# First-layer residual taken from the resident bf16 input by SBUF to SBUF transfers, in place of an fp32 copy in DRAM

## Chip, cores and metric

One Trainium2 chip, eight cores. Each core runs the same program on its own 2048 of the 16384 tokens, and nothing is exchanged. The metric is the device time of the slowest core, in microseconds (us).

## What is computed

For x of shape 4 x 4096 x 4096 (16384 tokens of D = 4096 features):

```python
bm  = mask.reshape(128, 32, 128, 32).sum(axis=(1, 3)) > 0      # 32 x 32 blocks
w   = weight with the blocks where bm is False set to 0
x   = layernorm(x + x @ w.T + bias)                            # first layer
p   = softmax(x @ Wr.T); the two largest of 8, scaled to sum 1 # routing
x   = layernorm(x + x @ Wb.T + bias2
                  + 2 * sum over experts of p * ((x @ A.T) @ B.T))
```

The term `x +` in the first line of the layer is the residual that this change is about.

## The kernel before, in words

Everything is kept transposed: features on the partitions, tokens along the free dimension. The 2048 tokens of a core are four groups (`tc`) of TW = 512. The 4096 output features of a layer are KT = 32 tiles (`n`) of 128. A *unit* is one output tile for one token group: 32 matmuls (line 389) that add into one PSUM bank, one for each slice `kt` of the input features. Layer 1 (`ph` 0) is 128 units, layer 2 another 128. `UNITS` (make_units, line 39) writes their order out: in layer 1 tiles 0 to 3 for token group 0, then for groups 1, 2 and 3 (units 0 to 15), then tile by tile with the four groups inside (tiles 4 to 27, units 16 to 111), then tiles 28 to 31 group by group.

`X` holds the whole input of the core in bf16, 128 KB in each partition, for the four token groups one after another. Its feature order is not the natural one: partition p, slice `kt` holds feature 32p + kt. So `X` serves as the moving operand with weights in the same order, while the 128 features of an output tile n, 128n to 128n + 127, lie in only four partitions of `X`, 4n to 4n + 3, with 32 features in each, 512 tokens (1 KB) each, one behind the other: 32 KB in a row.

The residual is needed with output feature on the partition. Before the change it is a second copy of the input in DRAM, `xr` (line 77), fp32, in the natural order, and the sync engine (SP) loads a 128 x 512 fp32 piece of 256 KB for each unit of layer 1 (line 278) into one of NXR = 4 slots `xres` (line 113) in the tile `ovB`. It waits before unit i until unit i - 4 has been evicted (line 277, semaphore `s_evict`), so that up to four pieces are ahead.

Who does what in layer 1:

- GpSimd (POOL) issues the loads that convert fp32 or int32 to bf16: the mask of a tile in two halves (line 209, each waits until VectorE has reduced the half before it in that staging slot), its weights (line 217, into one of NW = 4 buffers `wt`, free once TensorE is through with tile n - 4), and at the start the 32 pieces of `X` (line 224). The order of the start is mask 0, weights 0, X group 0 (8 pieces), mask 1, weights 1, half of group 1, mask 2, weights 2, the other half, mask 3, weights 3, groups 2 and 3.
- VectorE (DVE) reduces a mask to block flags (line 434, `mask_tile`), multiplies the weights by them (line 445), and evicts each unit (line 467): PSUM plus bias plus `xres`, to a bf16 slot `stg`. Then it adds the unit to the running sums for the layer norm (lines 480 and 488). Its program is in order: eviction of unit 0 stands before the mask of tile 1, that of unit 1 before the mask of tile 2, and so on.
- ScalarE (ACT) squares the unit (line 686) and issues its spill to DRAM, `rdr` (line 689).
- TensorE (PE) may be four units ahead of the eviction (NB = 4 banks, line 384).
- SP also brings the finished first layer back from `rdr` into `X` (`reload`, line 263, eight transfers of 512 KB for each token group), once TensorE is through with the group. These stand in the same queue as the loads of the residual.
- Near the end of layer 1 VectorE normalises `X` (lines 516 and 520), and layer 2 starts. Its residual is read from `X` directly (line 471).

The transfers of SP run on hardware queue q1, those of ACT on q10, those of GpSimd on software queue q0, all of them over the same 16 DMA engines.

Of the kernel before, what the change touches and what calls it, by code (L numbers as in the profile page):

```python
# [9 lines left out]
F32 = mybir.dt.float32  # L10
# [8 lines left out]
KT = D // 128  # L19
T = 2048  # L20
TW = 512
NTC = T // TW
# [10 lines left out]
NXR = 4  # L33
NSQ = 2
NO = 4
GRP = 4
# [17 lines left out]
NO_OF = {u: i + 1 for i, u in enumerate(UNITS)}  # L54
# [14 lines left out]
def build_program():  # L69
# [3 lines left out]
    def dram_in(name, shape, dt=F32):  # L73
        return nc.dram_tensor(name, shape, dt, kind="ExternalInput").ap()

    xk = dram_in("xk", [NTC, 8, 128, 4 * TW])
    xr = dram_in("xr", [KT, NTC, 128, TW])
    mask = dram_in("mask", [KT, 128, 4096], I32)
    w0 = dram_in("w0", [KT, 128, KT * 128])
    wb = dram_in("wb", [KT, 128, WT * 128])  # L80
# [17 lines left out]
    with contextlib.ExitStack() as st:  # L98
# [7 lines left out]
        X = sbuf("X", [128, NTC * KT * TW], BF16)  # L106
        wt = [sbuf(f"wt{i}", [128, WT * 128], BF16) for i in range(NW)]
        ovA = sbuf("ovA", [128, 4096], BF16)
        ovB = sbuf("ovB", [128, 4096], BF16)
        mstg = [ovA[:, i * 2048:(i + 1) * 2048] for i in range(2)]  # L110
        at = ovA[:, :]
        ostg = [ovA[:, i * 1024:(i + 1) * 1024].bitcast(F32) for i in range(NO)]
        xres = [ovB[:, i * 1024:(i + 1) * 1024].bitcast(F32)
                for i in range(NXR)]
        g_t = ovB[:, 0:2048]
        wx = ovB[:, 2048:2560]
        wnx = ovB[:, 2560:3072]
# [33 lines left out]
        def xt(tc, kt):  # L151
            o = (tc * KT + kt) * TW
            return X[:, o:o + TW]

        def xpiece(tc, p):
            o = (tc * KT + 4 * p) * TW
            return X[:, o:o + 4 * TW]


        s_x = [[sem(f"s_x{tc}_{p}") for p in range(8)] for tc in range(NTC)]  # L160
# [3 lines left out]
        s_xres = [sem(f"s_xres{i}") for i in range(NXR)]  # L164
# [9 lines left out]
        s_unit = sem("s_unit")  # L174
        s_evict = sem("s_evict")
# [79 lines left out]
        @block.sync  # L255
        def _(sy):
            sy.dma_start(bat[:, :], ba).then_inc(s_const[0], 16)
            sy.dma_start(bft[:, :], bf_).then_inc(s_const[1], 16)
            sy.dma_start(ident[:, :], identc).then_inc(s_const[2], 16)
            sy.dma_start(onesf[:, :], onesc).then_inc(s_const[3], 16)  # L260
            sy.dma_start(sel[:, :], selc).then_inc(s_const[4], 16)

            def reload(tc):
                sy.wait_ge(s_unit, NO_OF[(0, KT - 1, tc)])
                for p in range(8):
                    for kt in range(4 * p, 4 * p + 4):
                        i = NO_OF[(0, kt, tc)] - 1
                        sy.wait_ge(s_spill[i % NST], 16 * (i // NST + 1))
                    sy.dma_start(
                        xpiece(tc, p).rearrange("p (k t) -> p k t", t=TW),  # L270
                        rdr[tc, 4 * p:4 * p + 4, :, :].transpose([1, 0, 2])
                    ).then_inc(s_r[tc][p], 16)

            for i in range(L1_UNITS):
                _ph, n, tc = UNITS[i]
                if i >= NXR:
                    sy.wait_ge(s_evict, i - NXR + 1)
                sy.dma_start(xres[i % NXR], xr[n, tc, :, :]
                             ).then_inc(s_xres[i % NXR], 16)
                for c in range(3):  # L280
                    if i + 1 - NXR == NO_OF[(0, KT - 1, c)]:
                        reload(c)
            reload(3)

            for k in range(64 + 64):
                if k < 64:
                    i = NO_OF[(1, k % KT, k // KT)] - 1
                    sy.wait_ge(s_spill[i % NST], 16 * (i // NST + 1))
                    if k >= NST:
                        sy.wait_ge(s_fin, k - NST + 1)  # L290
                    else:
                        sy.wait_ge(s_spill[k % NST], 16 * (L2A_END // NST))
                        sy.wait_ge(s_s1, L2A_END)
                        sy.wait_ge(s_sq, L2A_END)
                    sy.dma_start(stg[k % NST][:, :], udr[k // KT, k % KT, :, :]
                                 ).then_inc(s_urel[k % NST], 16)
                if k >= NST:
                    j = k - NST
                    sy.wait_ge(s_fin, j + 1)
                    sy.dma_start(out[j // KT, j % KT, :, :], ostg[j % NO]  # L300
                                 ).then_inc(s_out[j % NO], 16)
            for j in range(124, 128):
                sy.wait_ge(s_fin, j + 1)
                sy.dma_start(out[j // KT, j % KT, :, :], ostg[j % NO]
                             ).then_inc(s_out[j % NO], 16)
            for s in s_out:
                sy.wait_ge(s, 16 * 128 // NO)
# [113 lines left out]
        def _(v):  # L421
# [31 lines left out]
            def evict(i):  # L453
                ph, n, tc = UNITS[i]
                bank = pm[i % NB]
                v.wait_ge(s_unit, i + 1)
                if ph == 2:
                    dst = xt(tc - 2, n)
                else:
                    dst = stg[i % NST][:, :]  # L460
                    if i >= NST:
                        v.wait_ge(s_s1, i - NST + 1)
                        v.wait_ge(s_sq, i - NST + 1)
                        v.wait_ge(s_spill[i % NST], 16 * (i // NST))
                if ph == 0:
                    v.wait_ge(s_xres[i % NXR], 16 * (i // NXR + 1))
                    v.scalar_tensor_tensor(  # L467
                        dst, bank[:, :], bat[:, n:n + 1], xres[i % NXR],
                        ALU.add, ALU.add).then_inc(s_evict, 1)
                else:  # L470
                    v.scalar_tensor_tensor(  # L471
                        dst, bank[:, :], bft[:, n:n + 1], xt(tc, n),
                        ALU.add, ALU.add).then_inc(s_evict, 1)
                sl = slice(tc * TW, (tc + 1) * TW)
                v.wait_ge(s_evict, i + 1)
                v.wait_ge(s_s1, i)
                if n == 0:
                    v.tensor_copy(S1[:, sl], dst).then_inc(s_s1, 1)
                else:
                    v.tensor_tensor(S1[:, sl], S1[:, sl], dst,  # L480
                                    ALU.add).then_inc(s_s1, 1)
                v.wait_ge(s_sq, i + 1)
                v.wait_ge(s_s2, i)
                if n == 0:
                    v.tensor_copy(S2[:, sl], sq[i % NSQ][:, :]
                                  ).then_inc(s_s2, 1)
                else:
                    v.tensor_tensor(S2[:, sl], S2[:, sl], sq[i % NSQ][:, :],  # L488
                                    ALU.add).then_inc(s_s2, 1)
# [100 lines left out]
            for i, (ph, n, tc) in enumerate(UNITS):  # L590
# [3 lines left out]
                if ph > 0 and n == 0:  # L594
# [4 lines left out]
                    route(tc)  # L599
                    weigh(tc)  # L600
                evict(i)

                if no <= 4 * (KT - GRP) - 2 and no >= 14 and (no + 2) % 4 == 0 \
# [135 lines left out]
```

## Time and profile before

| | |
|---|---|
| three runs | 2100.10, 2101.98, 2127.93 us |
| median | 2101.98 us |
| the profiled execution | 2101.44 us |
| its span, first to last instruction of the slowest core | 2099.9 us |
| spans of the eight cores | 2095.2 to 2099.9 us |
| mean granted TensorE clock | 0.958 to 0.959 |
| first layer's last unit ends | about 1001 us into the span |

The span and the time of the same execution differ by 1.5 us, so the sum can be made on the span. "Idle before" in a row of a group is time that the engine waited just before its instructions, with the one that released it. The DMA share is the mean busy share of the core's 16 DMA engines.

### The profile page before, as it was taken

To read this page: it belongs to the slowest core of one execution; us is meant where nothing else is said; L and a number is where in the kernel's file an instruction comes from. 1 tells how busy PE (TensorE), PEld (TensorE's weight loads), DVE (VectorE), ACT (ScalarE), POOL (GpSimd) and SP (SyncE) were. 2 spreads that over 40 slices of the span, in tenths; PEclk is the share of its full clock that TensorE was granted. 3 is DMA by queue.
4 is the path that set the end of the run, shared out by engine and by line. 5 is a ranking of instruction groups with operands and counts; after the bars stand their busy time and mean duration, and the time that the engine had idled before them with its cause. 6 is when DMAs were issued, how large, how long until landed. Compare 5 with 4: busy or idle time off the path is not lost.

```text
span 2099.9 us, 24481 instructions; the slowest of 8 cores (2095.2 to 2099.9 us)
## 1 busy us (share of the span) xinstructions
PE 1871.5 (89%) x8656; PEld 842.8 (40%) x8656; DVE 1102.8 (53%) x1469; ACT 176.0 (8%) x281; POOL 107.5 (5%) x198
## 2 busy tenths in 40 slices
PE   2379999999999999989299999999999999999930
PEld 0134444444444444434144444444444444444410
DVE  1333555555555555658836883223236666432398
ACT  0000000000000000000000101000001010000100
POOL 1200000000000000100000000000000000000000
PEclk9889999999999999999699999999999999999965
DMA  9997666666666666966706444544527878644144
GB/s 163 175 185 142 133 132 141 134 140 140 126 127 132 131 133 132 186 174 159 212 11 123 99 93 90 103 93 89 102 55 163 193 159 189 140 83 77 27 155 165
DMA packets 119401, 273.39 MB, mean 130 GB/s; under 512 B 12400, under 2 KB 61808, under 8 KB 106864
## 3 DMA queue, kind: packets, MB, share of 16 engines
q0 software_dynamic: 27936, 154.22, 43.7%
q1 hardware_dynamic: 63696, 92.43, 14.0%
q10 hardware_dynamic: 27648, 25.18, 3.5%
q8 instruction: 70, 1.15, 0.2%
q14 instruction: 51, 0.42, 0.1%
HBM read 367.27 MB, written 58.72 MB: 203 GB/s over the span
## 4 chain that ended last, share of the span: by engine, by line
PE 82%; DVE 7%; DMA 7%; issue 3%; POOL 0%; ACT 0%; DVEq 0%; ACTq 0%; POOLq 0%
PE pm L389 79%; DMA wt<-w 3%; DVE ovA L582 2%; DMA X<-xk 2%; DMA ovA<-mask 2%; PE pm L399 1%; DVE X L520 1%; DVE tmp L516 1%; PE ph L337 1%; DVE bs L434 1%; DVE S L480 0%; DVE stg L467 0%; PE pstB L323 0%; PE pstA L321 0%; PE plog L343 0%
## 5 line engine op out<-in xcount | busy, mean ns | idle before, releaser
L389 PE MATMUL pm<-X,wt 128*128 128x512 bf16 x8192 | 1810.0, 381 | 97.0 <-DVE wt L445 58.4
L389 PEld LDWEIGHTS pm<-X,wt 128*128 128x128 bf16 x8192 | 803.4, 98 | 1081.1 <-issue 130.7
L467 DVE SCALAR_TENSOR_TENSOR stg<-pm,bat,ovB 128x512 bf16<-128x512 f32 x128 | 96.1, 751 | 385.7 <-PE pm L389 379.8
L686 ACT ACTIVATE sq<-stg 128x512 f32<-128x512 bf16 x192 | 121.0, 630 | 1342.9 <-DVE stg L467 941.7
L488 DVE TENSOR_TENSOR S<-S,sq 128x512 f32<-128x512 f32 x248 | 171.8, 693 | 24.5 <-issue 3.1
L471 DVE SCALAR_TENSOR_TENSOR stg<-pm,bft,X 128x512 bf16<-128x512 f32 x64 | 48.1, 751 | 206.7 <-PE pm L399 200.2
L434 DVE TENSOR_REDUCE bs<-ovA 128x2 f32<-128x2048 bf16 x64 | 143.4, 2278 | 18.4 <-DMA ovA<-mask 18.4
L480 DVE TENSOR_TENSOR S<-S,stg 128x512 f32<-128x512 f32 x186 | 128.8, 693 | 33.2 <-DVE stg L467 21.4
L471 DVE SCALAR_TENSOR_TENSOR X<-pm,bft,X 128x512 bf16<-128x512 f32 x64 | 48.1, 751 | 184.0 <-PE pm L399 184.0
L583 DVE TENSOR_TENSOR ovA<-ovA,nmr 128x512 f32<-128x512 f32 x128 | 88.7, 693 | 14.8 <-DVE ovA L582 1.8
L220 POOL DMA_DIRECT2D wt<-wb x64 | 33.8, 528 | 1018.5 <-PE pm L399 887.6
L520 DVE TENSOR_TENSOR X<-tmp,nmr 128x1024 bf16<-128x1024 f32 x64 | 78.4, 1225 | 6.7
L516 DVE TENSOR_TENSOR tmp<-X,rstd 128x1024 f32<-128x1024 bf16 x64 | 78.2, 1222 | 5.3 <-DVE X L520 2.5
L686 ACT ACTIVATE sq<-X 128x512 f32<-128x512 bf16 x64 | 40.3, 630 | 398.5 <-DVE X L471 398.5
L445 DVE TENSOR_SCALAR wt<-wt,q 128x1024 bf16<-128x1024 bf16 x128 | 54.4, 488 | 36.4 <-DMA wt<-w 32.2
L209 POOL DMA_DIRECT2D ovA<-mask x64 | 34.1, 533 | 730.8 <-DVE bs L434 729.9
L399 PE MATMUL pm<-ovB,wt 128*128 128x512 bf16 x128 | 48.5, 379 | 4.4 <-DVE ovB L567 4.4
L480 DVE TENSOR_TENSOR S<-S,X 128x512 f32<-128x512 f32 x62 | 42.9, 693 | 10.7 <-DVE X L471 10.7
L582 DVE TENSOR_TENSOR ovA<-X,rstd 128x512 f32<-128x512 bf16 x64 | 43.9, 687 | 0.2 <-DVE nmr L506 0.2
L582 DVE TENSOR_TENSOR ovA<-stg,rstd 128x512 f32<-128x512 bf16 x64 | 43.8, 685 | 0.0
L353 PE MATMUL pstA<-sel,lgT 128*128 128x8 f32 x32 | 4.7, 274 | 38.9 <-DVE lgT L529 38.9
L337 PE MATMUL ph<-X,ovA 128*128 128x512 bf16 x128 | 28.3, 379 | 0.0
(47 smaller groups left out, 174.4 us busy)
## 6 DMA issues: line engine op xcount, KB each, us to landing
wt<-wb POOLq DMA_DIRECT2D x64, 1056.0 KB, 9.1
ovA<-mask POOLq DMA_DIRECT2D x64, 512.0 KB, 8.7
wt<-w POOLq DMA_DIRECT2D x32, 1024.0 KB, 15.2
ovB<-xr SPq DMA_DIRECT2D x128, 256.0 KB, 8.8
out<-ovA SPq DMA_DIRECT2D x128, 256.0 KB, 2.9
X<-xk POOLq DMA_DIRECT2D x32, 512.0 KB, 42.3
rdr<-stg ACTq DMA_DIRECT2D x128, 128.0 KB, 8.9
X<-rdr SPq DMA_DIRECT2D x32, 512.0 KB, 10.2
```

Source lines behind the costliest of these rows:

```text
L389: mm = t.matmul(bank[:, :], w[:, kt * 128:(kt + 1) * 128], xt(tc, kt), start=(kt == 0), stop=(ph == 0 and kt == KT - 1))
L399: mm = t.matmul(bank[:, :], w[:, KT * 128:(KT + 1) * 128], g_t[:, tc * TW:(tc + 1) * TW], start=False, stop=True)
L434: v.tensor_reduce(bs[:, 2 * h:2 * h + 2].unsqueeze(2), mstg[h].rearrange("p (b e) -> p b e", e=1024), AX, ALU.add).then_inc(s_mred, 1)
L467: v.scalar_tensor_tensor(dst, bank[:, :], bat[:, n:n + 1], xres[i % NXR], ALU.add, ALU.add).then_inc(s_evict, 1)
L471: v.scalar_tensor_tensor(dst, bank[:, :], bft[:, n:n + 1], xt(tc, n), ALU.add, ALU.add).then_inc(s_evict, 1)
L480: v.tensor_tensor(S1[:, sl], S1[:, sl], dst, ALU.add).then_inc(s_s1, 1)
L488: v.tensor_tensor(S2[:, sl], S2[:, sl], sq[i % NSQ][:, :], ALU.add).then_inc(s_s2, 1)
L516: step(v.tensor_tensor(ts, xs, rstd[:, :].unsqueeze(1).broadcast_to([128, 2, TW]), ALU.mult))
L520: v.tensor_tensor(xs, ts, nmr[:, :].unsqueeze(1).broadcast_to([128, 2, TW]), ALU.subtract).then_inc(s_x1, 1)
L582: step(v.tensor_tensor(ostg[j % NO], src, rstd[:, :], ALU.mult))
L583: v.tensor_tensor(ostg[j % NO], ostg[j % NO], nmr[:, :], ALU.subtract).then_inc(s_fin, 1)
L686: sc.activation(sq[i % NSQ][:, :], src, AF.Square).then_inc(s_sq, 1)
```

## The change

`xr` and its input on the host go. For each unit four transfers on SP's queue copy the 32 KB runs of the four partitions of `X` to 32 partitions each of the slot `xres`, which is now bf16 (1 KB in a partition, 128 KB in all). VectorE waits for all four. Before the first unit of each token group in the first 16 units SP waits until all eight pieces of that group of `X` have landed. `reload` waits for the eviction of the group's last unit in place of its matmuls.

```diff
-    xr = dram_in("xr", [KT, NTC, 128, TW])
...
-        xres = [ovB[:, i * 1024:(i + 1) * 1024].bitcast(F32)
-                for i in range(NXR)]
+        xres = [ovB[:, i * TW:(i + 1) * TW] for i in range(NXR)]
...
             def reload(tc):
-                sy.wait_ge(s_unit, NO_OF[(0, KT - 1, tc)])
+                sy.wait_ge(s_evict, NO_OF[(0, KT - 1, tc)])
...
                 if i >= NXR:
                     sy.wait_ge(s_evict, i - NXR + 1)
-                sy.dma_start(xres[i % NXR], xr[n, tc, :, :]
-                             ).then_inc(s_xres[i % NXR], 16)
+                if i % GRP == 0 and i < NTC * GRP:
+                    for p in range(8):
+                        sy.wait_ge(s_x[tc][p], 16)
+
+                o = tc * KT * TW
+                for b in range(4):
+                    sy.dma_start(
+                        xres[i % NXR][32 * b:32 * b + 32, :],
+                        X[4 * n + b:4 * n + b + 1, o:o + KT * TW].rearrange(
+                            "p (k t) -> p k t", t=TW)
+                    ).then_inc(s_xres[i % NXR], 16)
...
                 if ph == 0:
-                    v.wait_ge(s_xres[i % NXR], 16 * (i // NXR + 1))
+                    v.wait_ge(s_xres[i % NXR], 64 * (i // NXR + 1))
```

## Rows read from the trace of the kernel before

**Rows 1.** Page: the chain that ended last, by engine
```profile
PE 82%; DVE 7%; DMA 7%; issue 3%; POOL 0%; ACT 0%; DVEq 0%; ACTq 0%; POOLq 0%
```

**Rows 2.** PE's waits, us, times, longest: 0 to 260, then 900 to 1000
```profile
PE pm L389 <- DVE wt L445: 48.5, 3, 17.9
...
PE pm L389 <- DVE wt L445: 8.4, 1, 8.4
```

**Rows 3.** Chain that ended last, 0 to 260: start us, us, what
```profile
50.73 0.76 DVE stg L467
...
57.79 24.47 DMA ovA<-mask
...
85.69 29.91 DMA wt<-w
...
117.52 142.49 PE pm L389 x647
```

**Rows 4.** Stretches: PE, PEld, DVE, ACT, POOL busy, clock, DMA share, GB/s
```profile
60.00:80.00 20.00, 9.15 (x32) 3.52 (x32) 5.00 (x8) 0.63 (x1) 0.96 (x2) 0.97 1.05 175
...
400.00:427.60 27.60, 27.60 (x130) 12.49 (x129) 14.28 (x19) 2.49 (x4) 1.72 (x3) 1.00 0.63 128
...
844.00:872.00 28.00, 28.00 (x132) 12.68 (x130) 18.42 (x23) 1.89 (x3) 3.16 (x6) 1.00 1.03 189
```

**Rows 5.** DMA queues, 400 to 800: packets, MB, share; issues with landing
```profile
q0 software_dynamic: 6395, 31.11, 47.0%
q1 hardware_dynamic: 8359, 15.22, 13.4%
q10 hardware_dynamic: 8348, 7.60, 5.5%
...
ovB<-xr SPq DMA_DIRECT2D x59, 256.0 KB, 8.5
```

**Rows 6.** Timeline of POOL: first mask halves of two tiles in a row
```profile
782.01 0.53 POOL L209 DMA_DIRECT2D ovA<-mask  x1 [24.12 <-DVE bs L434]
...
809.64 0.54 POOL L209 DMA_DIRECT2D ovA<-mask  x1 [24.12 <-DVE bs L434]
```

**Rows 7.** Page: evictions with fp32 and with bf16 residual, busy, mean ns
```profile
L467 DVE SCALAR_TENSOR_TENSOR stg<-pm,bat,ovB 128x512 bf16<-128x512 f32 x128 | 96.1, 751 | 385.7 <-PE pm L389 379.8
...
L471 DVE SCALAR_TENSOR_TENSOR stg<-pm,bft,X 128x512 bf16<-128x512 f32 x64 | 48.1, 751 | 206.7 <-PE pm L399 200.2
```

**Rows 8.** DMA, 963.5 to 966.5, nearly all reloads: packets, MB, rate; queue's share
```profile
DMA packets 1127, 1.13 MB, mean 376 GB/s; under 512 B 34, under 2 KB 1126, under 8 KB 1126
...
q1 hardware_dynamic: 1073, 1.06, 101.6%
```

**Rows 9.** Timeline of PE: pieces of X group 0 arriving, early and late
```profile
32.77 1.86 PE L389 MATMUL pm<-X,wt 128*128 128x512 bf16 x4 [2.15 <-DMA X<-xk]
36.66 1.86 PE L389 MATMUL pm<-X,wt 128*128 128x512 bf16 x4 [2.02 <-DMA X<-xk]
...
45.56 1.87 PE L389 MATMUL pm<-X,wt 128*128 128x512 bf16 x4 [0.96 <-DMA X<-xk]
48.69 1.86 PE L389 MATMUL pm<-X,wt 128*128 128x512 bf16 x4 [1.26 <-DMA X<-xk]
```

**Rows 10.** Loads of the residual: the first four (3.4 to 6.3)
```profile
L278 SPq DMA_DIRECT2D ovB<-xr x4: 643/816/1348, 3.4 to 6.3; - x4
...
DMA to landing us min/median/max: 21.8/25.6/30.4
```

**Rows 11.** A layer-2 weight load at 993.0, then the reload issued at 994.8
```profile
L220 POOL DMA_DIRECT2D wt<-wb x1: 527/527/527, 993.0 to 993.0; - x1
...
DMA to landing us min/median/max: 11.2/11.2/11.2
...
L269 SPq DMA_DIRECT2D X<-rdr x1: 408/408/408, 994.8 to 994.8; - x1
...
DMA to landing us min/median/max: 11.6/11.6/11.6
```

More of the change, by code:

```diff
@@ L730 @@
                        .reshape(NTC, 8, 128, 4 * TW))
-        m["xr"] = cont(xc.reshape(NTC, TW, KT, 128).transpose(2, 0, 3, 1))
         in_maps.append(m)
```

## Prediction

> **What bounds the kernel now.** Read first the chain that ended last: TensorE holds 82% of it, and DMA 7% [rows 1]. So time is made or lost only where TensorE waits, and the next view is its waits by stretch. Where the residual is used there are two such places: 48.5 us at the start, for weights that VectorE has masked, and 8.4 us near 900 us, for the same [rows 2]. From 117.52 us TensorE runs without a gap into the middle of layer 1 [rows 3]; there a tile of four units takes 27.63 us (809.64 less 782.01) [rows 6], or 6.91 us a unit.
>
> Then comes what stands behind these waits. The chain of the start is a ladder: eviction of unit 0, mask of tile 1, GpSimd's next mask load (24.5 us to land), and last the weights of tile 3 (29.9 us) [rows 3]. The DMA engines are full there, share 1.05 [rows 4]. In the middle of layer 1 the share is only 0.63, and 1.03 in the last tiles [rows 4]. By queue the middle is 47.0% for GpSimd's loads, 13.4% for q1, which there is the residual alone, and 5.5% for the spills [rows 5]. Per tile of 27.63 us this is 13.0, 3.7 and 1.5 us of all 16 engines, 9.4 us spare. A load of the residual costs 0.134 x 400 / 59 = 0.91 us.
>
> **The change part by part.** *Removed:* 128 loads of 0.91 us, 3.7 us a tile, and 33.5 MB of reads from DRAM. In the middle this frees engines that have room, so it is worth nothing. The SP instructions, the wait on the eviction four units back, and the reload's new wait are off the path: SP's loop has waited for that eviction anyway before it comes to the reload.
>
> *VectorE:* the eviction takes 751 ns with the fp32 residual and 751 ns with a bf16 one (line 471) [rows 7]. No change.
>
> *Added:* four copies a unit of 32 KB each, 1 KB packets, 16 a tile. All 128 packets of a unit are read from four neighbouring partitions. The trace has no copy out of so few partitions, so I bound it. A 1 KB packet holds an engine for 0.0454 us in a stretch full of them (1.016 x 3 us x 16 / 1073) [rows 8]. If 16 engines work at once on packets of a copy, 32 packets take 0.09 us: the lower end. If the few partitions let only one packet through at a time, at the rate that one engine has, a copy takes 32 x 0.0454 = 1.45 us, and a unit 5.8 us of its 6.91: the upper end. I take 1.25 us, near the upper end, because the packet's 0.0454 us also holds what an engine spends by itself, which can overlap with another engine's read, and because the reads do all go to one corner of the memory.
>
> The Trainium skill bears on this ("SBUF — State Buffer", section "Door 1: The DMA port swizzle"): partitions reach the DMA side through 16 ports, 0 to 3 share one port, and a transfer on these four alone was measured at 27.6 GB/s. By that a copy would take 1.19 us, and the sum below would end at 2173 us. No row here shows it.
>
> Now, what does an engine do while it waits for such a packet? If it holds, the copies take engine time, and the question is how many run beside GpSimd's loads. Rows on turns: while the four residual loads of the start were in the queue, a 512 KB piece of `X` came every 3.9 us, after them every 3.1 us [rows 9], and they landed from 21.8 to 30.4 us after issue [rows 10]. So one load of q1 (0.91 us) went between two of q0. Near 1000 us a reload with 32 packets an engine, issued 1.8 us after a weight load with 8, landed at 1006.4, the weights at 1004.2 [rows 11]. So a turn seems to be a whole transfer's share on an engine, not one packet: with packet by packet 32 would have outlasted two weight loads. The change cuts one turn a unit into four.
>
> The Trainium skill says the same ("DMA: Bandwidth & Descriptors", section "Queues, rings and completion order"): an engine goes round its queues a packet of several descriptors at a time, 9 to 17 typically. The two rows before agree with that, though neither shows a packet's bounds. Had it been one descriptor at a time, the rival "room enough" below would be the likelier.
>
> GpSimd's three loads of a tile come together and need 13.0 us. In that time q1 gets some three turns, three copies of 16. The other 13 run after them, with nothing else to fill the engines: 13 x 1.25 = 16.25 us. With the spills' 1.5 us a tile takes 13.0 + 1.5 + 16.25 = 30.75 us, 3.1 us above the 27.63 that TensorE needs. (It breaks even at (27.63 - 14.5) / 13 = 1.01 us a copy.) Tiles 4 to 27, 24 of them: 24 x 3.1 = 75 us. With 1.45 us a copy: 33.35, 5.7 us over, 137 us. With 0.09: nothing. VectorE then waits for the copy in its eviction, and behind it stand the sums, the masks and the release of TensorE's bank.
>
> *The last four tiles* are DMA-full already [rows 4] and their weights late by 8.4 us [rows 2]. They come in 56 us, eight units: 8 x 0.91 = 7.3 us go, 32 copies come, 12 of them in the turns beside q0's 12 transfers, 20 x 1.25 = 25 us. +17 us.
>
> *The start.* The first four loads no longer stand before X group 0: 4 x 0.91 = 3.6 us earlier. But now the copy of unit 0 can be issued only when the last piece has landed, and needs four turns in a full queue, between a mask half, the weights of tile 1 (twice a piece's bytes, about 6.5 us) and a piece: 3.1 + 6.5 + 3.1 + 3.1 = 16, and it lands near 62 us, with the eviction at 62 in place of 50.7 us [rows 3]. The ladder then issues the next mask at about 67. Before, its second half landed at 82.3 (57.8 + 24.5) [rows 3]; less the two halves' own moves and the landing, about 8 us, the queue held older loads until about 74, or 70 after the change. So it is refilled just before it runs dry, and the delay is hidden by a margin of 3 us; without that cover it costs up to 11 us. The three units that follow have more room. Later copies up to unit 15 land up to 20 us late, against three banks of lead, 20.7 us. I take -3 us for the start.
>
> Sum: -3 + 75 + 17 = +89. The profiled execution took 2101.4 us, 0.5 under the median of the runs shown, so 2190 us. The end of layer 1 (VectorE's normalisation, while TensorE waits) and layer 2 have no part of the change and move as a block.
>
> **The rivals.** *Room enough* (not slower, the other side): a copy takes under 1.0 us, or the engines work on q0's loads while a copy's packets wait, so that the copies cost them nothing: at 1.0 us a copy 13.0 + 1.5 + 13.0 = 27.5 us, under 27.63, and with time shared 16 x 1.45 = 23.2 us. For it: 9.4 us of spare and four slots of lead. Against it: 5.8 us of 6.91 by the row's rate. Gains are then -3 at the start, and in the last tiles 7.3 us less of competing load against 32 x 0.09 = 2.9 of copies, -4: 2094; with packet-sized turns and a contended corner it is up to 2115. I say 2096.
>
> *Only the start pays.* Room in the middle, but the eviction of unit 0 comes later than 62 and the queue runs dry: +11 for the ladder, up to +14 where the copies of units 8 to 12 come later than the banks allow: 2120.
>
> *The copy alone is longer than a unit.* At 1.75 us a copy, four take 7 us, with the loads beside them 13.0 + 1.5 + 22.75 = 37.2 a tile, +9.6 x 24 = 230, +30 at the end: 2360. It decides from where the few partitions give less than one engine's rate. Nothing in the rows shows such a loss, as none reads one corner from 16 engines.
>
> *Less DRAM traffic helps.* 128 x 256 KB are no longer read. A gain of 2%, 42 us, would need most of the 57 us of waits at both places [rows 2] to be DRAM's. Against it: only some seven of these loads stand before the end of the first wait and eight beside the second, 15 x 0.91 = 14 us in all, so even with every one of them worth double it is 28 us: 2073.
>
> **How the numbers follow.** Forecast (the middle bound by copies) 0.47, copy longer than a unit 0.08; both slower by over 2%. Room enough 0.33, only the start 0.08: within 2% (42 us, about what a measurement of this kernel can tell from no change). The gain from DRAM has 0.04, all of what I give to faster. So faster 0.04, same 0.41, slower 0.55. The forecast alone spans 2138 to 2257 (1.1 to 1.45 us a copy). To leave out no more than 2 in 10 the range has to take in room enough: 2091 to 2280.
>
> **What would show it.** Right: q1's share in the middle goes from 13.4% to over 50%; the DMA share there goes from 0.63 to about 1; a tile takes about 30.8 us on POOL's timeline; VectorE's eviction waits for the DMA of `ovB`, and TensorE for `stg` evictions in the middle; eviction 0 near 62 us. Wrong: a tile still takes 27.6 us, q1's share stays under 20% (the few partitions do not matter) or is high while the tile stays (the engines share their time); the first is a failure of the price of a copy, the second of the turns. If eviction 0 comes near 52 us, the turns are packets.

## Result and profile after

The changed kernel takes 2096.96 us against 2101.98: a ratio of 0.9975 with a 95% interval of 0.9965 to 0.9985, and 0.9971 (0.9959 to 0.9983) when it was run a second time. Some executions of every kernel are slow, with the cores of one or both dies at a lower granted clock; the ratios and the ranges of times here leave them out. That is 5 us less, far inside the 2% that the chances were made for, and on the other side of zero from the forecast. 2190 us was wrong. The rival *room enough* is what happened in the middle of layer 1. That its figure, 2096, is met so closely is in part luck: it was made of -3 at the start and -4 in the last tiles, and below they come out near -5 and 0.

The changes show first in the queues, here for 400 to 800 us, to be held against [rows 5].

```profile
q0 software_dynamic: 6142, 30.00, 50.0%
q1 hardware_dynamic: 11305, 7.72, 29.9%
q10 hardware_dynamic: 8603, 7.83, 6.1%
```

q1 moves half the bytes of before (7.72 in place of 15.22 MB) and takes more than twice the share, 29.9% in place of 13.4%. So the copies are far from the 0.09 us of the lower end: 0.299 x 400 us over some 232 copies is 0.52 us of all 16 engines for one. All queues together are at 86%, where before they were at 66%. And TensorE loses nothing by it. The same stretch, with PE, PEld, DVE, ACT, POOL, clock, DMA share and GB/s as in [rows 4]:

```profile
400.00:800.00 400.00, 400.00 (x1855) 181.32 (x1853) 211.38 (x272) 36.61 (x58) 24.54 (x42) 1.00 0.86 115
```

The kernel before has 1855 matmuls in this stretch too. A tile takes what it took, 27.63 us (747.67 less 720.04, as before [rows 6]), by GpSimd's timeline:

```profile
720.04 0.53 POOL L207 DMA_DIRECT2D ovA<-mask  x1 [24.13 <-DVE bs L441]
...
747.67 0.53 POOL L207 DMA_DIRECT2D ovA<-mask  x1 [24.12 <-DVE bs L441]
```

Now the start, by the chain that ended last, against [rows 3]:

```profile
46.56 10.64 DMA ovB<-X
...
57.29 0.76 DVE stg L474
...
66.03 9.76 PE pm L396 x32
...
83.73 25.55 DMA wt<-w
...
111.21 148.99 PE pm L396 x679
```

The residual of unit 0 is in the chain: the first of its four copies is issued at 44.68 us, the last at 46.56, that one lands 10.64 us later, and the eviction comes at 57.29 in place of 50.73 us. Unit 1 starts at 66.0, two later than before. But the weights of tile 3 are in earlier and unit 3, from which TensorE runs without a gap, starts at 111.21 in place of 117.52. The two traces are of different cores. The median over the eight cores of each trace, read from the timelines of TensorE, is 116.2 before and 111.3 after, 4.9 us. That is as much as the whole gain, but one trace is not good to a microsecond: in the trace of the changed kernel's second series of runs it is 112.4, 3.8 us earlier than before. The last piece of X group 0 is used 3.5 us earlier (44.8 in place of 48.3; 45.3 in the second trace).

Near the end of layer 1 nothing is won. The waits of TensorE from 820 to 1000 us (us, times, longest), of the slowest core before and of the slowest after:

```profile
PE pm L389 <- DVE wt L445: 9.9, 2, 8.4
...
PE pm L396 <- DVE wt L452: 10.2, 2, 9.3
PE pm L396 <- DVE stg L474: 1.8, 1, 1.8
```

The cores differ much here: the waits for masked weights have a median of 8.5 us before, 9.1 after, and 7.2 in the second trace, where they run from 4.0 to 10.2.

### The profile page after: what moved, and what is told of

It reads as the page before. It is cut to its first block, busy times and chain, and to the rows that moved or that the text cites. A ratio compares the mean times of both kernels' runs of the same rounds, so it can differ in the third digit from the quotient of the medians.

```text
span 2094.4 us, 24897 instructions; the slowest of 8 cores (2086.1 to 2094.4 us)
## 1 busy us (share of the span) xinstructions
PE 1872.7 (89%) x8656; PEld 843.3 (40%) x8656; DVE 1102.7 (53%) x1469; ACT 176.3 (8%) x281; POOL 107.5 (5%) x198
## 4 chain that ended last, share of the span: by engine, by line
PE 83%; DVE 7%; DMA 5%; issue 3%; POOL 0%; ACT 0%; DVEq 0%; SPq 0%; ACTq 0%; POOLq 0%
PE pm L396 80%; DVE ovA L589 2%; DMA wt<-w 2%; DMA X<-xk 2%; PE pm L406 1%; DVE X L527 1%; DVE tmp L523 1%; DMA ovA<-mask 1%; PE ph L344 1%; DVE bs L441 1%; DMA ovB<-X 1%; DVE S L487 0%; DVE stg L474 0%; PE pstB L330 0%; PE pstA L328 0%
## 5 line engine op out<-in xcount | busy, mean ns | idle before, releaser
L495 DVE TENSOR_TENSOR S<-S,sq 128x512 f32<-128x512 f32 x248 | 171.6, 692 | 24.7 <-issue 3.1
L207 POOL DMA_DIRECT2D ovA<-mask x64 | 34.1, 533 | 726.4 <-DVE bs L441 725.6
L452 DVE TENSOR_SCALAR wt<-wt,q 128x1024 bf16<-128x1024 bf16 x128 | 54.6, 489 | 25.7 <-DMA wt<-w 21.1
```

The costliest lines, as they stand in the source:

```text
L495: v.tensor_tensor(S2[:, sl], S2[:, sl], sq[i % NSQ][:, :], ALU.add).then_inc(s_s2, 1)
```

## Experiments

**Transfers alone.** How much do four neighbouring partitions give, and what is a turn of a queue? A kernel with only the transfers, stage after stage; the lines are those of stages A, B and D, `row(p)` is the 32 KB of partition p:

```diff
+            for j in range(16):
+                sy.dma_start(seg(j), row(4 * (j // 4) + j % 4)).then_inc(sA, 16)
+            sy.wait_ge(sA, 16 * 16)
+            for j in range(16):
+                sy.dma_start(seg(j), row(far(j))).then_inc(sB, 16)
...
+            for j in range(8):
+                sy.dma_start(seg(j), row(j % 4)).then_inc(sD, 16)
...
```

`4 * (j // 4) + j % 4` is j. So stages A and F read partitions 0 to 15, four neighbours after four neighbours, as the first units of the kernel do, and only stage D keeps to partitions 0 to 3. The 16 copies of a tile in the middle all read the same four, so it is D that is like them, and not A, as the expectation below has it.

> The kernel's work is left out; only transfers are measured, stage after stage, each stage begun when the one before has landed: (A) 16 copies of 32 KB as in the change, four neighbouring partitions as source, alone on SP's queue; (B) the same 16 with the four sources of a unit in distant partitions; (C) four copies of 128 KB from 128 partitions; (D) 16 copies from the same four partitions, half issued by SP, half by ACT; (E) eight 512 KB mask loads of GpSimd alone; (F), (G), (H) the same loads beside the copies of A, B, C. Theory 1 (the few partitions give one engine's rate, about 29 GB/s, as the middle of the changed kernel shows when GpSimd's loads are absent): A takes 16 x 1.13 = 18 us, D the same 18 us although it is issued twice as fast, B less than half of A, C 4 x 0.37 + 2 = about 4 us. Rival (SP's issue, 0.58 us a copy in the changed kernel, sets the pace): A and B both take 16 x 0.58 = 9 us, D half of that. On turns: if a queue's turn is a whole transfer's share on an engine, the 16 copies of F and G land one for each load of GpSimd (3.1 us apart) while the loads last, and the four of H land in 4 turns; if a turn is a packet (8 a load), all 16 copies, 32 packets an engine, land within 4 loads, 12 us, and H's 4, also 32 packets, need the same 12 us.

SP's timeline (start, us until its last issue ended), stages A, B, C, D, F, G, H:

```profile
18.89 12.06 SPq L155 DMA_DIRECT2D dst<-X  x16
35.07 10.00 SPq L158 DMA_DIRECT2D dst<-X  x16
47.29 2.46 SPq L161 DMA_DIRECT2D dst<-X  x4
51.27 13.09 SPq L165 DMA_DIRECT2D dst<-X  x8
102.97 11.62 SPq L170 DMA_DIRECT2D dst<-X  x16
133.74 11.33 SPq L174 DMA_DIRECT2D dst<-X  x16
163.40 3.33 SPq L178 DMA_DIRECT2D dst<-X  x4
```

and what SP then waited for until the last of a stage had landed, for H, G, F, D and A in this order:

```profile
SPq L180 <- DMA dst<-X: 11.8, 1, 11.8
...
SPq L175 <- DMA dst<-X: 13.4, 1, 13.4
SPq L171 <- DMA dst<-X: 12.4, 1, 12.4
...
SPq L166 <- DMA dst<-X: 7.7, 1, 7.7
...
SPq L156 <- DMA dst<-X: 4.0, 1, 4.0
```

| stage | issue + wait, us | per copy or transfer |
|---|---|---|
| A, 16 copies, partitions 0 to 15 | 12.06 + 4.0 = 16.1 | 1.00 |
| B, 16 copies, distant | 10.00 + 2.1 = 12.1 | 0.76 |
| D, 8 from SP and 8 from ACT, partitions 0 to 3 | 13.09 + 7.7 = 20.8 | 1.30 |
| F, 16 copies, partitions 0 to 15, beside loads | 11.62 + 12.4 = 24.0 | 1.50 |
| G, 16 copies, distant, beside loads | 11.33 + 13.4 = 24.7 | 1.55 |
| H, 4 transfers of 128 KB, beside loads | 3.33 + 11.8 = 15.1 | 3.8 |

Four partitions do give about the rate of one engine: in D, issued from two queues at once, a copy takes 1.30 us (25 GB/s). B, at 0.76, is held mostly by SP, whose issue of a copy lasts 0.63 us there. So the price I took, 1.25 us, was good.

The turns I had wrong. If each of the 16 copies had waited for a load, eight of them would have come after the last load, at 30 us. In F all were through in 24.0 us, when 55 of the loads' 72 packets an engine had moved (877 by queue q0 from 103 to 127 us, over 16 engines). On each engine a copy is two packets of data and one of under 512 B that signals completion: 768 packets for the 16 copies, 256 of them small, so 48 an engine. H is 32 and 4, 36. 24.0 / 48 = 0.50 us and 15.1 / 36 = 0.42 us, about the time of one packet of GpSimd's (30 us for eight loads of 9 packets each, or 0.42 us). So the two queues share an engine about packet for packet, whichever transfers the packets belong to. Whether they change over after every packet or after several, the counts do not say. H by itself would also fit turns of a whole transfer, 4 x 3.8 = 15.2 us; F does not.

The loads were not held up either. After it had issued eight loads GpSimd waited 26.21 us for them alone (idle time in the first line) and 26.20 us beside F's copies (second line); on the other cores it was 0.2 to 1.2 us longer beside the copies:

```profile
103.44 4.23 POOL L135 DMA_DIRECT2D ld<-mask  x8 [26.21 <-DMA ld<-mask]
133.87 4.23 POOL L139 DMA_DIRECT2D ld<-mask  x8 [26.20 <-DMA ld<-mask]
```

**Distant sources.** The same four copies, out of partitions far from each other. The residual that is added is then of other features; only the time counts here.

```diff
+def SP(n, b):
+    return (4 * n + 20 * b + 64 * (b % 2)) % 128
...
-                        X[4 * n + b:4 * n + b + 1, o:o + KT * TW].rearrange(
+                        X[SP(n, b):SP(n, b) + 1, o:o + KT * TW].rearrange(
```

> The changed kernel with the four source partitions of a unit far apart (4n, 4n + 84, 4n + 40, 4n + 124, modulo 128) in place of 4n to 4n + 3; so the residual that is added is of other features. Theory 1 (the corner's rate stretches the copies, but engines are free for other queues): the time is that of the changed kernel within 0.2%, q1's share in 400 to 800 us falls from 29.9% to well under 20%, and a copy lands sooner. Rival (the 0.5 us of engine share a copy is the cost of small transfers, whatever the source): the share stays near 30%. If the corner also cost time at the start, this version is some us faster than the changed one.

2092.01 us, ratio 0.9957 (0.9937 to 0.9976). The queues in 400 to 800 us:

```profile
q0 software_dynamic: 6195, 30.36, 44.5%
q1 hardware_dynamic: 11326, 7.75, 14.4%
```

As many packets and bytes as in the changed kernel, and half the share. So the share counts the wait of packets at the crowded partitions. That halving gives nothing in the middle, where TensorE is busy throughout in both. The version is 4 to 5 us faster than the changed kernel. Most of that is seen in the last tiles, where TensorE's waits for masked weights are 4.7 us against 9.1 (median of the cores).

**A fifth and a sixth copy.** Where is the bound?

```diff
+                xo = 2048 + (i % NXR) * TW
+                for b in range(1):      # and range(2)
+                    sy.dma_start(
+                        ovB[32 * b:32 * b + 32, xo:xo + TW],
+                        X[4 * n + b:4 * n + b + 1, o:o + KT * TW].rearrange(
+                            "p (k t) -> p k t", t=TW)
+                    ).then_inc(s_xres[i % NXR], 16)
-                    v.wait_ge(s_xres[i % NXR], 64 * (i // NXR + 1))
+                    v.wait_ge(s_xres[i % NXR], 80 * (i // NXR + 1))
```

> The changed kernel with a fifth copy of 32 KB for each unit, out of partition 4n again, into an unused part of the slot tile; VectorE waits for it too. Theory of the prediction (engines are held while packets wait for the corner, three copies a tile go beside GpSimd's loads): a tile needs 13.8 + 1.7 + 17 x 1.13 = 34.7 us, 7 over, so about 2097 + 24 x 7 = 2265 us, tiles of 34.7 us. Theory 1 (engines are shared; only the corner's own time counts): 20 x 1.13 = 22.6 us a tile, under 27.6: 2097 to 2105 us.

> Six copies of 32 KB for each unit. Prediction's theory: 13.8 + 1.7 + 21 x 1.13 = 39.2 us a tile, 2097 + 24 x 11.6 = 2375 us. Theory 1: the corner needs 24 x 1.13 = 27.1 us a tile, just under 27.6, so from 2097 to about 2125 us. If turns limit as well (three copies beside the 13.8 us of GpSimd's loads, the rest after them), 21 x 1.13 = 23.7 us in the 13.8 that are left, then it is near the prediction's figure less the spills.

Five copies: 2098.15 us, ratio 0.9986 (0.9976 to 0.9996), some 2 us over the changed kernel's ratio. The prediction's working would have made it 2265. The queues in 400 to 800 us, where the sum stays at 86% as with four copies:

```profile
q0 software_dynamic: 6172, 30.21, 46.7%
q1 hardware_dynamic: 13954, 9.54, 33.4%
q10 hardware_dynamic: 8434, 7.67, 6.2%
```

Six: 2201.38 us, ratio 1.0478 (1.0461 to 1.0494). Its VectorE waits, 0 to 1100 us, and two steps of GpSimd's timeline, four tiles apart:

```profile
DVE stg L481 <- DMA ovB<-X: 368.1, 65, 36.6
```

```profile
403.96 0.53 POOL L207 DMA_DIRECT2D ovA<-mask  x1 [28.87 <-DVE bs L448]
...
537.70 0.53 POOL L207 DMA_DIRECT2D ovA<-mask  x1 [31.64 <-DVE bs L448]
```

(537.70 - 403.96) / 4 = 33.4 us a tile, and 24 copies in it: 1.39 us a copy. These are slow tiles; between 230 and 860 us the mean of all eight cores is 31.6 us a tile, 1.32 us a copy, beside D's 1.30. Five copies at that rate are 20 x 1.32 = 26.4 us, under TensorE's 27.63, and six are over it. So the copies alone reach their bound between five and six a unit. At four they take 16 x 1.32 = 21.1 us and there are 6.5 to spare. The loads' 13 us lie beside them, not before them: one after the other the loads and four copies a unit would be 34.1 us. Over 24 tiles the 4 us more a tile are 95 of the 104 us between the two versions. TensorE has gaps now, and from 300 to 800 us its granted clock is 0.95 to 0.96, against 1.00 with four copies; whether that costs anything beside the copies is not shown. My own expectation for six, up to 2125, took 1.13 us a copy, which is too little.

**Six copies from distant partitions.** This one has its blocks laid out as in the version with another layout, further down. Is it the partitions' rate that binds at six, or SP and the engines?

```diff
+                        X[part_of(n, b + 2):part_of(n, b + 2) + 1,
+                          o:o + KT * TW].rearrange(
```

> Six copies of 32 KB for each unit, as in the version that went to 2201 us, but out of distant partitions. Theory 1 (the bound of that version is the rate of the one corner, 24 x 1.36 = 32.6 us a tile): with other ports it fits again, about 2093 to 2100 us, tiles of 27.63 us. Rival (SP's issue of six transfers a unit, or their engine time, was the bound): it stays near 2200 us.

2097.04 us, ratio 0.9961 (0.9946 to 0.9976). VectorE waits once for a copy, unit 0's:

```profile
DVE stg L493 <- PE pm L415: 351.9, 87, 10.3
DVE stg L493 <- DMA ovB<-X: 38.5, 1, 38.5
```

It has the same number of transfers, packets and bytes as the version at 1.0478. So the rate of the few neighbouring partitions was that version's bound, and not SP's issue or the engines' own time.

**Loads cut in four.** The turns once more, in the kernel before:

```diff
-                sy.dma_start(xres[i % NXR], xr[n, tc, :, :]
-                             ).then_inc(s_xres[i % NXR], 16)
+                for b in range(4):
+                    sy.dma_start(xres[i % NXR][32 * b:32 * b + 32, :],
+                                 xr[n, tc, 32 * b:32 * b + 32, :]
+                                 ).then_inc(s_xres[i % NXR], 16)
```

> The kernel before with each 256 KB residual load cut into four of 32 partitions: same bytes, 12 descriptors an engine (8 of data, 4 of completion) in place of 9. The prediction's turns (a whole transfer each): in the full start a unit's four loads need four turns, so the last lands 9 + 3 x 3.1 = 18 us or more after its issue (12.9 us at most before), and the ladder slips. Turns of single packets, as the transfers alone showed: the last lands 12/9 of the time of before, 12 to 17 us at the start, 5 to 6 in the middle, and the kernel's time stays within 2 us of before.

2103.86 us, ratio 1.0002 (0.9993 to 1.0012). The four loads issued from 53.0 to 54.4 us, in the full queue:

```profile
L279 SPq DMA_DIRECT2D ovB<-xr x4: 312/422/466, 53.0 to 54.4; - x4
...
DMA to landing us min/median/max: 7.1/9.0/11.1
```

All have landed by 54.4 + 11.1 = 65.5, 12.5 us after the first was issued. One whole load at this place took 11.5 us before, and 12.9 and 12.5 at the next two. Four turns of a whole transfer would have been 18 or more.

**The wait alone.** What of the start's gain is the new place of the residual, what the smaller transfer?

```diff
+                if i % GRP == 0 and i < NTC * GRP:
+                    for p in range(8):
+                        sy.wait_ge(s_x[tc][p], 16)
                 sy.dma_start(xres[i % NXR], xr[n, tc, :, :]
```

> The kernel before, with only the change's wait: SP loads the fp32 residual of the first 16 units no sooner than their group of X has landed. It separates the new place from the smaller transfer. Theory A (the start gains by engine time taken out of the full queue, 0.91 us a load less what a copy takes): X group 0 lands 3.6 us earlier, but the same loads come right after it, so unit 3's weights are no earlier than before, 117.5 us, and the time is 2100 to 2103 us. Rival (the place is the gain: nothing of the residual stands before the first group): unit 3 starts near 114 us and the time is about 2098 us.

2101.04 us, ratio 0.9992 (0.9983 to 1.0001). By the cores' medians X group 0 lands at 44.8 us, as after the change, but unit 3 starts at 115.6, 0.6 us before the kernel before (116.2) and 4.3 after the changed one (111.3). Loads that are only moved take their time before tile 3's weights instead.

**Half the bytes at the old place.** Only the left half of each residual is loaded; the right half that is added is zeros or old data.

```diff
+                if i == 0:
+                    sy.wait_ge(s_zero, 1)
-                sy.dma_start(xres[i % NXR], xr[n, tc, :, :]
+                sy.dma_start(xres[i % NXR][:, 0:TW // 2],
+                             xr[n, tc, :, 0:TW // 2]
                              ).then_inc(s_xres[i % NXR], 16)
...
+            v.memset(ovB[:, :], 0.0).then_inc(s_v, 1)
...
```

> The kernel before, in its old order, with only the left half of each residual loaded (128 KB in 1 KB packets from DRAM; the right half of the addition gets zeros or old data), and the slot tile cleared once at the start, before the first load. Theory A: a load takes some 0.37 us of the engines in place of 0.91, seven stand before unit 3's weights, 7 x 0.54 = 3.8 us: unit 3 starts near 114 us, the time is about 2098 us, half of it before X group 0 has landed. Rival (it is DRAM's reads that count): half the change's reads are still there, so half its gain, 2099.5 us; or the place of the loads: 2102 us.

Ratio 0.9976 (0.9966 to 0.9986), as much as the change. By the profile it is not clear where from: unit 3 starts at 117.4 by the cores' medians, 1.2 us later than in the trace of the kernel before. The kernel before itself took 2105.5 us beside this run, 3.5 more than in the runs shown first, so the two traces are hardly comparable to a microsecond. The ratio speaks for fewer bytes and less packet time, but where in the kernel the gain lies is not shown, nor whether it is the engines' time or DRAM's reads, of which it has half.

**A layout that keeps the residual's sources apart.** The distant sources of the second experiment were of other features. Here the input blocks of 32 features are laid over the partitions in another order, for X, the weights of layer 1 and the masks alike, so that the copies are of the right ones:

```diff
+def part_of(n, b):
+    return 4 * ((n + 5 * b + 16 * (b % 2)) % 32) + b
...
-                        X[4 * n + b:4 * n + b + 1, o:o + KT * TW].rearrange(
+                        X[part_of(n, b):part_of(n, b) + 1,
+                          o:o + KT * TW].rearrange(
...
-        "mask": cont(mask.reshape(KT, 128, 4096)),
-        "w0": cont(w0.reshape(KT, 128, KT * 128)),
+        "mask": cont(mask.reshape(KT, 128, 4096)[:, BLOCK_AT]),
+        "w0": cont(w0.reshape(KT, 128, KT * 128)[:, BLOCK_AT]),
...
-                       .reshape(NTC, 8, 128, 4 * TW))
+                       .reshape(NTC, 8, 128, 4 * TW)[:, :, BLOCK_AT])
```

> The changed kernel with the input blocks of 32 features laid out over the partitions in another order on the host (X, weights of layer 1 and masks alike), so that the four partitions that a unit's residual is copied from are far apart, on different ports by the trace of the version with distant sources. If the few partitions' rate costs only in the last tiles, where the queue is full, this is the time of that version, 2092 us, 5 us under the changed kernel, and q1's share in the middle is about 14%. If the wrong data of that version played a part, 2097 us.

Ratio 0.9953 (0.9938 to 0.9968), with q1 at 16.9% in the middle. Once more beside the changed kernel on one chip:

> The changed kernel once more, beside the version with distant partitions on the same chip. Its ratio to the kernel before was 0.9975; 0.997 to 0.998 again.

> The version with distant partitions, next to the changed kernel on one chip. If its 4 to 5 us are real they come from the waits for masked weights in the last tiles (4.7 us in place of 9.1, median of the cores): a ratio of 0.995 to 0.9955, 0.002 under the changed kernel's. If they were a difference between chips: the same ratio as the changed kernel.

The changed kernel 2097.21 us, 0.9971 (0.9959 to 0.9983); this version 2093.24 us, 0.9952 (0.9938 to 0.9966). The intervals of the ratios overlap, but on this one chip all times of the version, 2091.57 to 2094.18, are under all those of the changed kernel, 2095.68 to 2098.06. Its TensorE waits from 820 to 1000 us, against 10.2 in the changed kernel's first trace:

```profile
PE pm L407 <- DVE wt L463: 5.0, 1, 5.0
PE pm L407 <- DVE stg L485: 1.8, 1, 1.8
```

By the cores' medians of this pair the waits for masked weights are 5.0 against 7.2 us, and unit 3 starts at 111.8 against 112.4: some 3 of the 4 us are seen, the rest is not placed. With its variant below it is the fastest version here, 0.5% under the kernel before.

**Masks before evictions.** Does the late eviction of unit 0 cost anything?

```diff
-                if ph == 0 and tc == 0 and n < GRP:
-                    mask_tile(n)
+                if i == 0:
+                    mask_tile(0)
+                if ph == 0 and tc == 0 and n < GRP - 1:
+                    mask_tile(n + 1)
```

> The version with distant partitions, and VectorE masks the weights of tile 1 before it evicts unit 0, those of tile 2 before unit 1, those of tile 3 before unit 2, so that the late copy of unit 0 stands no longer before the ladder of masks. If the queue of GpSimd's loads never ran dry behind the late eviction, as the prediction had it, units 1 and 2 start earlier but unit 3, whose weights come last through a full queue, starts within 1 us of that version's 113 us, and the time stays at 2092 to 2093 us. Rival: the late eviction costs, and this version is 2 to 8 us faster.

Ratio 0.9948 (0.9936 to 0.9960), the same as without it. TensorE's timeline at the starts of units 1, 2 and 3:

```profile
59.93 8.76 PE L407 MATMUL pm<-X,wt 128*128 128x512 bf16 x31 [13.13 <-DVE wt L463]
85.88 9.43 PE L407 MATMUL pm<-X,wt 128*128 128x512 bf16 x32 [17.19 <-DVE wt L463]
112.81 1.44 PE L407 MATMUL pm<-X,wt 128*128 128x512 bf16 x3 [17.50 <-DVE wt L463]
```

Unit 1 is 7 us earlier than in that version's trace (67.18), unit 3 is where it was (112.98; by the cores' medians 112.8 against 111.8). The late eviction is covered.

## Why the prediction was wrong

**The failed step** is the sum for the middle: "The other 13 run after them, with nothing else to fill the engines", and so 13.0 + 1.5 + 16.25 = 30.75 us a tile. It rests on two readings, and both fell.

The first is that an engine waiting for the crowded partitions is lost to the other queues. The price of a copy was right: 1.30 and 1.32 us measured for the 1.25 I took. But it is the time of the partitions. Of the engines' time a copy takes 0.52 us by q1's share, and 0.25 with distant sources (14.4% of 400 us by 232). Nor do the shares simply add up: a fifth copy at the same crowded place raised q1 to 33.4%, left the sum of the queues at 86% and cost 2 us in all. The two resources have to be summed apart. The partitions': 16 x 1.32 = 21.1 us of 27.63. The engines': 86% of it. Neither is full, so the tile stays at 27.63 us where 30.75 was forecast. I had this as the rival *room enough*, "with time shared 16 x 1.45 = 23.2 us", and gave it 0.33.

The second is the turns: "a turn seems to be a whole transfer's share on an engine". The transfers alone and the loads cut in four say that it is not: there the queues share an engine about packet for packet, so that all the copies of a tile can go beside the loads, and not three of 16. The row that misled me was the reload of 32 packets that landed 2.2 us after a weight load of 8 [rows 11]. I took it that packet by packet it would have outlasted two weight loads, but no second weight load was in its way. The next was issued at 1001.81 us, and between the two landings, from 1004.2 to 1006.4 us, q1 moved 538 packets and q0 8. At 0.0454 us a packet 2.2 us are enough for 48 packets an engine, so the row fits either reading. The others I held to be proof, X's pieces at 3.9 and 3.1 us [rows 9], have 8 packets on each side and fit both readings too. The page "DMA: Bandwidth & Descriptors" of the Trainium skill (section "Queues, rings and completion order") says that an engine takes a packet of typically 9 to 17 descriptors from one queue before it goes to the next; its descriptor is what the rows here count as a packet. Stage F agrees with it as far as a turn may hold several of the copies, of three descriptors each, and does not if a turn ends with a copy. Whether a turn is one descriptor or nine, no run here shows.

**The signs.** Of the signs that the prediction named, the tile of 27.6 us and q1's higher share came together: the failure of the turns, by its own words. Eviction 0 came at 57.3 us, between the 62 of whole turns and the 52 of packets.

**Two sums** in it are slightly off and change nothing: with 1.19 us a copy the total is 2171 and not 2173, and with 1.1 us the forecast starts at 2141 and not 2138.

**What was right.** VectorE's eviction is 751 ns with the bf16 residual too. The removed loads are worth nothing in the middle. The port of the Trainium skill's page "SBUF — State Buffer" (section "Door 1: The DMA port swizzle"), 27.6 GB/s for partitions 0 to 3, is near what the trace shows: 25 GB/s in stage D. Distant partitions, on other ports by that section's map, undo it: 1.0478 became 0.9961 with six copies.

**The start** had the right sign and mechanism, and too small a size. X group 0 came 3.5 us earlier for the 3.6 worked out. Eviction 0 was put at 62 us for four whole turns and came at 57.29, the four copies landing within 12.5 us of the first issue. That it would be covered by the older loads in the queue was right, and the last experiment shows it. But I stopped at -3, where the three later loads before tile 3's weights save another 3 x 0.91 = 2.7 us: 3.6 + 2.7 = 6.3, less what the copies cost. Measured are 4.9 us by the cores' medians, and 3.8 by the second trace. That these loads are the reason is argued and not shown: with half their bytes the ratio fell as much, and unit 3 was no earlier.

**The last tiles** were to cost 17 us by the same wrong sum; they cost nothing clear against the kernel before (9.1 and 7.2 us of waits for masked weights against 8.5), and 4.4 and 2.2 against distant sources. There, where the queue is full, the crowding costs something, as the forecast had it in kind.

## What to carry to other kernels

A copy out of a few partitions has two prices, that of the partitions' port and that of the engines, and they are summed apart: compare the port's total in a period with the period, and the engines' shares by themselves. A high DMA share can be packets that wait in line at one place, so test it with one copy more or less, or other sources, before counting it as work. Where the layout is free, lay what is copied together on partitions far apart.

## What was not expected of the hardware

- Packets at crowded partitions count as busy in the profile's DMA share: 29.9% against 14.4% for the same packets and bytes.
- The issue of a copy from one partition holds SP for 0.58 us (0.559 to 0.611 for unit 0's), that of a 256 KB load 0.33 us. Six copies a unit are 3.5 us of 6.9 and did not bind.
- The step from five to six copies a unit is sharp: 2098 to 2201 us.
- Copies from partitions 0 to 3 alone took 1.30 us each from two queues; from partitions 0 to 15, four neighbours after four, 1.00 us each from one queue. Sources and queues differ both, so which of them makes the difference was not tried.
